# Two float16 parts and heads in pairs on the halves of TensorE's rows, in a full attention over 2048 keys

### Which function is being tuned?

```python
x = x + attn_a(layernorm(x))     # 16 heads, 44 keys at fixed offsets per token
x = x + ffn(layernorm(x))        # 8 groups of 512 tokens, two linear maps with no function between
# the third sub-layer, b = 2, l = 2048, H = 16, DH = 16:
qkv = (layernorm(x) @ Wqkv).reshape(b, l, 3, H, DH); q, k, v = ...
q = q * cos + rotate_half(q) * sin;  k = k * cos + rotate_half(k) * sin
scores = einsum('bqhd,bkhd->bhqk', q, k) * DH ** -0.5
attn = softmax(scores, axis=-1)
x = x + einsum('bhqk,bkhd->bqhd', attn, v).reshape(b, l, d) @ Wo
x = x + ffn(layernorm(x))
```

### What does the change do?

It does the following.

- q and k are written as two float16 parts instead of three bfloat16 parts. The stack has three products, 48 rows, and two rows for the negative maximum: 50 rows in place of 99. To keep float16 in range, a power of two for q and for k is worked out once from the weights ("norm") and put on the columns of Wqkv, and the exponential's scale is read from a register that undoes it.
- Even heads of a group lie on rows 0 to 49, odd heads on rows 64 to 113. Two score matmuls in a row thus use different halves of TensorE's rows and write different banks.
- A unit of the maximum is now 128 queries by 512 keys of two heads, with one matmul on each half, in place of 128 queries by 1024 keys of one head. VectorE still reduces 128 x 1024 elements per unit.
- In a key tile the order becomes: two scores, unit, two scores, unit, four value matmuls, which are still those of the key tile before.
- One step of ScalarE ("rest") and one of VectorE per quarter of q and k leave the local stage, and two of five small VectorE steps leave the work on the maxima. The scratch of the local stage lies in other places, and TensorE's and GpSimd's loops over the iterations are written out.

```diff
-PARTS = 3
+PARTS = 2
-Q_STACK = [0, 0, 0, 1, 1, 2]
-K_STACK = [0, 1, 2, 0, 1, 0]
-KROWS = 6 * HD
+Q_STACK = [0, 0, 1]
+K_STACK = [0, 1, 0]
+KROWS = len(Q_STACK) * HD
+SROWS = KROWS + PARTS
+HALF_ROWS = P // 2
+PAIRS = GRP // 2
...
+def negative_maxima(dve, A, mx, step, taken):
+    nm, nmp = A["nm"][:, :].rearrange("p (t m) -> p t m", t=2), A["nmp"]
+    dve.tensor_reduce(nm, mx[:, :, :, :], AX_X, ALU.max, negate=True).then_inc(step, 1)
+    dve.wait_ge(step, taken + 1)
+    dve.tensor_scalar(nmp[:, 0, :, 0, :], nm, 1.0 / UNIT, None, ALU.mult).then_inc(step, 1)
+    dve.wait_ge(step, taken + 2)
+    dve.scalar_tensor_tensor(out=nmp[:, 0, :, 1, :], in0=nm, scalar=1.0 / UNIT, in1=nmp[:, 0, :, 0, :],
+                             op0=ALU.mult, op1=ALU.subtract).then_inc(step, 1)
...
-                elif what == "rest":
-                    act.wait_ge(rope_rest, j * 4 + i + 1)
-                    act.copy(parts(j, i)[:, 1, :], rope_q[:, i % 2, :]).then_inc(rope_low, 1)
...
-            def max_unit(u, taken, nq, nslot):
-                j, qt, half = unit_place(u)
-                for kc in range(2):
-                    c0 = (2 * half + kc) * CH
-                    mm = pe.matmul(ps_m[:, u % 2, kc * CH:(kc + 1) * CH],
-                                   qs[0:KROWS, bass.ds(nq, 1), j, qt * P:(qt + 1) * P].rearrange("p a t -> p (a t)"),
-                                   ks[0:KROWS, bass.ds(nslot, 1), j, c0:c0 + CH].rearrange("p a t -> p (a t)"),
-                                   start=True, stop=True)
+            def max_unit(u, taken, q, slot):
+                pe.wait_ge(m_read, taken - 1)
+                pair, tile, quarter = unit_place(u)
+                for t in range(2):
+                    rows = half(t, 0, KROWS)
+                    mm = pe.matmul(ps_m[:, u % 2, t, :], qs[rows, q, pair, tile * P:(tile + 1) * P],
+                                   ks[rows, slot, pair, quarter * CH:(quarter + 1) * CH], start=True, stop=True)
                 mm.then_inc(m_ps, 1)
...
-                pe.matmul(ps_s[:, op % SB, :],
-                          ks[0:KROWS + PARTS, bass.ds(slot, 1), j, kt * P:(kt + 1) * P].rearrange("p a t -> p (a t)"),
-                          qs[0:KROWS + PARTS, bass.ds(q, 1), j, :].rearrange("p a t -> p (a t)"),
+                rows = half(j % 2, 0, SROWS)
+                pe.matmul(ps_s[:, op % SB, :], ks[rows, slot, j // 2, kt * P:(kt + 1) * P], qs[rows, q, j // 2, :],
                           start=True, stop=True).then_inc(s_ps, 1)
...
-                    for j in range(GRP):
-                        score(x, GRP * kt + j, q, slot)
-                        if sets and sets[ahead] and j in FILL_AFTER:
-                            e = PER_TILE * kt + FILL_AFTER.index(j)
-                            max_unit((CARRY + e) % MAXU, x * MAXU + (CARRY + e), *sets[ahead])
...
-                    weigh((kt - 1) % KT, (x - 1) * SCORES + GRP * kt)
+                    score(x, GRP * kt, q, slot)
+                    score(x, GRP * kt + 1, q, slot)
+                    tile_max(x, PER_TILE * kt)
+                    if GRP * kt + 2 == ROWS_AT and x < ITERS:
+                        bank_free(x, ROWS_AT)
+                        max_rows(x, ROWS_AT % SB)
+                    score(x, GRP * kt + 2, q, slot)
+                    score(x, GRP * kt + 3, q, slot)
+                    tile_max(x, PER_TILE * kt + 1)
+                    if y * KT + kt >= LAG:
+                        weigh((y * KT + kt - LAG) // KT, (kt - LAG) % KT)
...
-                        act.activation(pr[:, kt % 4, j, :], ps_s[:, op % SB, :], ACT.Exp, scale=HD ** -0.5).then_inc(p_ready, 1)
-                        if n == 4 and not first:
+                        act.activation(pr[:, kt % 4, j, :], ps_s[:, op % SB, :], ACT.Exp, scale=exp_scale).then_inc(p_ready, 1)
+                        if n == 5 and not first:
```

More of the change, by code:

```diff
@@ L13 @@
 F32 = mybir.dt.float32
-BF16 = mybir.dt.bfloat16
+F16 = mybir.dt.float16
+U32 = mybir.dt.uint32
 ALU = mybir.AluOpType
@@ L343, in local_stage @@
[L343 to L348, removed]
+        qparts = sb("qparts", [P, 2, PARTS, CH], F16)
@@ new lines, in local_stage @@
+        nrm = sb("nrm", [P, 2], F32)
+        bound = sb("bound", [P, 2], F32)
+        factor = sb("factor", [P, 2], F32)
+        both = sb("factors", [P, 1], F32)
+        vb = sb("vb", [P, TILES, H, SLOT], F32)
+        ks, qs, mx0, mx1, nm, nmp, nmt, identb, escale = (
+            A[n] for n in ("ks", "qs", "mx0", "mx1", "nm", "nmp", "nmt", "identb", "escale"))
+        fold_room = ks[:, 0, :, :].rearrange("p a t -> p (a t)").bitcast(F32)
+        vr = ks[:, 1:HG, :, :].rearrange("p g a t -> p (g a t)").bitcast(F32).rearrange("p (k n) -> p k n", k=VRING)
@@ new lines, in local_stage @@
+        qT = qs[:, 0:2, :, :].rearrange("p n a t -> p (n a t)").bitcast(F32).rearrange("p (k n) -> p k n", k=KC)
+        q_room = qs[:, 2:, :, :].rearrange("p n a t -> p (n a t)").bitcast(F32)
+        kT = q_room[:, 0:4864].rearrange("p (k n) -> p k n", k=KC)
+        v64 = q_room[:, 4864:6912].rearrange("p (k c n) -> p k c n", k=TILES, c=KC)
+        room = sb("room", [P, 16384], F32)
+        rope_a = room[:, 0:512]
+        rope_b = room[:, 512:1024]
+        prod_d = room[:, 1024:4096].rearrange("p (k n) -> p k n", k=RING)
@@ L576, in ahead_load @@
             def ahead_load(n):
[L577 to L581, removed]
+                t, i = n % 2, n // 2
+                rows = slice(HALF_ROWS * t + HD * i, HALF_ROWS * t + HD * (i + 1))
+                pool.dma_start(ks[rows, 0, :, :], D["k_d"][K_STACK[i], :, t:GRP:2, CH:CH + T]).then_inc(ahead_ld, 16)
             def ahead_q(n):
@@ L624, in ahead @@
             def ahead(u):
-                x, head, tile, kc = ahead_place(u)
+                x, t, m, kc = ahead_place(u)
+                pair, tile = m // TILES, m % TILES
+                rows = slice(HALF_ROWS * t, HALF_ROWS * t + KROWS)
                 if u == 0:
@@ L631, in ahead @@
                 need(pe, ahead_read, u - 2)
-                pe.matmul(PS[:, AHEAD_BANKS[u % 3], :], qs[0:KROWS, x, head, tile * P:(tile + 1) * P],
-                          ks[0:KROWS, 0, head, kc * CH:(kc + 1) * CH], start=True, stop=True).then_inc(ahead_ps, 1)
+                pe.matmul(PS[:, AHEAD_BANKS[u % 3], :], qs[rows, x, pair, tile * P:(tile + 1) * P],
+                          ks[rows, 0, pair, kc * CH:(kc + 1) * CH], start=True, stop=True).then_inc(ahead_ps, 1)
             def products(j, s):
@@ L795, in step @@
                     act.dma_start(D["bc_d"][i + 1].unsqueeze(0), bc[:, :]).then_inc(fold_stored, 16)
+                elif what == "norm" and i == 0:
+                    act.wait_ge(late_ld, 32)
+                    for m in range(2):
+                        squares = a0[:, 4 * m:4 * m + 4, :].rearrange("p h t -> p (h t)").rearrange("p (k n) -> p k n", k=KC)
+                        act.activation(squares, wqkv_b[:, :, m * C:(m + 1) * C], ACT.Square,
+                                       accum_out=nrm[:, m:m + 1]).then_inc(nrm_sb, 1)
+                elif what == "norm":
+                    act.wait_ge(nrm_ps, 1)
+                    act.activation(bound[:, :], PS[:, L_BANK, 0:2], ACT.Sqrt, scale=float(C * C)).then_inc(bound_sb, 1)
                 elif what == "h_center":
@@ L923, in step, with after @@
-                    dve.wait_ge(nm_step, 4)
-                    dve.tensor_tensor(nmp[:, 2, :], nmr[:, :], nmp[:, 1, :], ALU.subtract).then_inc(nm_step, 1)
+                    negative_maxima(dve, A, mx0, nm_step, 0)
                 elif what == "ahead_rows":
                     dve.wait_ge(nmt_ps, 1)
-                    dve.tensor_copy(nmt[:, :], PS[0:PARTS * 16, SC_BANK, 0:P // 2].bitcast(BF16)).then_inc(nmt_sb, 1)
+                    dve.tensor_copy(nmt[:, :], PS[0:PARTS * 16, SC_BANK, 0:P // 2].bitcast(F16)).then_inc(nmt_sb, 1)
+                elif what == "norm":
+                    def after(n):
+                        dve.wait_ge(factor_step, n)
+                    dve.wait_ge(bound_sb, 1)
+                    dve.tensor_scalar(bound[:, :], bound[:, :], 2.0 ** -40, 2.0 ** 60, ALU.max, ALU.min).then_inc(factor_step, 1)
+                    after(1)
+                    power = bound[:, :].bitcast(U32)
+                    dve.tensor_scalar(power, power, EXPONENT, None, ALU.bitwise_and).then_inc(factor_step, 1)
+                    after(2)
+                    dve.tensor_scalar(bound[:, :], bound[:, :], 1.0 / TOP, None, ALU.mult).then_inc(factor_step, 1)
+                    after(3)
+                    dve.reciprocal(factor[:, :], bound[:, :]).then_inc(factor_step, 1)
+                    after(4)
+                    dve.tensor_tensor(both[:, :], factor[:, 0:1], factor[:, 1:2], ALU.mult).then_inc(factor_step, 1)
+                    after(5)
+                    dve.tensor_scalar(both[:, :], both[:, :], HD ** 0.5, None, ALU.mult).then_inc(factor_step, 1)
+                    after(6)
```

(151 more changed lines are left out.)

217 lines of the change are left out of this document (88 added, 129 removed).

### What did one profiled run look like?

The page is one execution under the profiler, slowest core; times in us unless marked ns, Lnnn a source line. Parts: engine busy times, 40 slices in busy tenths (PEclk is TensorE's granted clock), DMA queues, the critical chain, the costliest instruction groups (busy, mean ns, idle before and its releaser), DMA issues. The chain is left out here.

```text
span 2386.1 us, 48158 instructions
## 1 busy us (share of the span) xinstructions
PE 2279.3 (96%) x14400; PEld 858.3 (36%) x14400; DVE 1923.3 (81%) x2283; ACT 1562.7 (65%) x3606; POOL 778.6 (33%) x1019
## 2 busy tenths in 40 slices
PE   7899999999978699999999999999999999999988
PEld 5344545545434222333333333333333333333233
DVE  4787998999868588888888888888888888888546
ACT  0356666766633277777777777777777777777831
POOL 2699999999941142020020020020000000051200
PEclk9999999999988699999999999999999999999999
DMA  8365666675674295040050050050000000030221
GB/s 283 105 144 120 151 143 166 145 174 122 156 158 104 81 108 72 18 60 3 12 66 3 12 65 4 11 64 5 6 17 5 3 20 4 4 111 25 75 94 53
DMA packets 235187, 177.17 MB, mean 74 GB/s; under 512 B 153286, under 2 KB 204822, under 8 KB 235078
## 3 DMA queue, kind: packets, MB, share of 16 engines
q1 hardware_dynamic: 199132, 113.20, 20.2%
q0 software_dynamic: 16480, 43.52, 11.5%
q10 hardware_dynamic: 19472, 19.12, 2.5%
HBM read 110.29 MB, written 48.31 MB: 66 GB/s over the span
## 5 line engine op out<-in xcount | busy, mean ns | idle before, releaser
L1359 ACT ACTIVATE pr<-ps_s 128x512 f32<-128x512 f32 x2048 | 1114.3, 598 | 333.3 <-PE ps_s L1286 309.1
L1373 DVE TENSOR_REDUCE mx<-ps_m 128x1 f32<-128x1024 f32 x980 | 1154.2, 1219 | 218.5 <-PE ps_m L1257 212.4
L1286 PE MATMUL ps_s<-qs,ks 99*128 (+1 forms) x2048 | 701.9, 382 | 22.2 <-SPq L1158 12.9
L1257 PE MATMUL ps_m<-ks,qs 96*128 (+1 forms) x1960 | 585.9, 379 | 0.3 <-issue 0.2
L1295 PE MATMUL ps_o<-pr,vg 128*32 128x512 f32 x4096 | 545.5, 605 | 0.2
L557 POOL TENSOR_TENSOR qs<-ks 128x512 f32<-128x512 f32 x336 | 420.0, 1283 | 71.3 <-ACT ks L807 51.2
L1286 PEld LDWEIGHTS ps_s<-qs,ks 99*128 (+1 forms) x2048 | 195.5, 96 | 655.1 <-issue 425.6
L1200 POOL DMA_DIRECT2D vg<-vb_d x24 | 19.7, 820 | 1152.1 <-PE ps_o L1295 1075.8
L1257 PEld LDWEIGHTS ps_m<-ks,qs 96*128 (+1 forms) x1960 | 190.0, 98 | 173.7 <-issue 10.2
L882 DVE TENSOR_TENSOR ks<-PSa,ks 128x512 f32<-128x512 f32 x368 | 234.2, 678 | 13.5 <-PE PSa L648 11.6
L648 PE MATMUL PSa<-ks,sj 128*32 128x512 f32 x736 | 195.1, 603 | 9.4 <-POOL qs L557 4.8
(11 more groups left out here) (190 smaller groups left out, 2005.9 us busy)
## 6 DMA issues: line engine op xcount, KB each, us to landing
qs<-skew SPq DMA_DIRECT2D x128, 208.0 KB, 4.2
ks<-k_d POOLq DMA_DIRECT2D x48, 256.0 KB, 9.2
qs<-q_d POOLq DMA_DIRECT2D x180, 64.0 KB, 9.0
skew<-attn SPq DMA_DIRECT2D x64, 164.0 KB, 4.3
tail_room<-in_W SPq DMA_DIRECT2D x32, 256.0 KB, 3.4
tail_room<-in_W2T SPq DMA_DIRECT2D x32, 256.0 KB, 4.3
vb_d<-vb SPq DMA_DIRECT2D x8, 1024.0 KB, 6.2
qs<-ks SPq DMA_DIRECT2D x26, 256.0 KB, 6.4
```

What stands on the lines that cost most here:

```text
L1257: mm = pe.matmul(ps_m[:, u % 2, kc * CH:(kc + 1) * CH], qs[0:KROWS, bass.ds(nq, 1), j, qt * P:(qt + 1) * P].rearrange("p a t -> p (a t)"), ...
L1286: pe.matmul(ps_s[:, op % SB, :], ks[0:KROWS + PARTS, bass.ds(slot, 1), j, kt * P:(kt + 1) * P].rearrange("p a t -> p (a t)"), qs[0:KROWS + ...
L1359: act.activation(pr[:, kt % 4, j, :], ps_s[:, op % SB, :], ACT.Exp, scale=HD ** -0.5).then_inc(p_ready, 1)
L1373: dve.tensor_reduce(mx[:, j * TILES + qt, half:half + 1], ps_m[:, u % 2, :], AX_X, ALU.max).then_inc(m_read, 1)
```

### What were the times without the change?

| | |
|---|---|
| median of three runs | 2386.79 us (2386.57 to 2387.79) |
| the profiled execution | 2386.1 us |
| PE, TensorE matmul, busy | 2279.3 us (96%) |
| DVE, VectorE, busy | 1923.3 us (81%) |
| ACT, ScalarE, busy | 1562.7 us (65%) |
| POOL, GpSimd, busy | 778.6 us (33%) |

### Faster or slower?

New time over old: 0.9635, so faster.

The changed kernel takes 2299.57 us (2291.27 to 2308.63, four runs) against 2386.68 us (2380.55 to 2387.79, four runs): a ratio of 0.9635, with a 95% interval of 0.9606 to 0.9664. It is faster, by 87 us of the 174 us that the prediction summed up.

A forecast was written before the change was run, and what follows sets the result against it. The prediction took VectorE to replace TensorE as the limit of the full attention, at about 2.50 us per key tile instead of 2.83. It summed 2387 - 164 - 10 = 2213 us, with a range of 2165 to 2310 us.

The forecast's parts named there:

- the 174 us that the prediction summed up: Whole kernel: 164 us from shorter key tiles in the full attention and 10 us from the local stage.
- TensorE was the limit, and the halves overlap: Full attention: TensorE sets the pace; pairing on row halves cuts eight matmuls from 1.84 to about 0.95 us.
- VectorE as the new limit, with 0.1 us for hand-overs, 2.50 us per key tile: Full attention: two reductions 2.36 us, small steps 0.05 and hand-overs 0.1 make about 2.50 us per key tile, saving 164 us.
- The local stage 10 us shorter: Local stage: one ScalarE step and one VectorE step fewer per quarter of q and k, counted as 10 us.
- Nothing for the last key tiles: End of the full attention: savings counted only for the 31 of 32 iterations that make maxima.
- The clock as the way to a slower kernel: Full attention: TensorE busy about 78%; at half clock 3.9 us per key tile, kernel about 2900 us; slower chance 0.07.

### Why was the prediction right in direction and range, and where its sum was wrong?

**TensorE was the limit, and the halves overlap: right.** The prediction said that the eight score and maximum matmuls, 1.84 us per key tile, would become four pairs on the two halves of the rows, about 0.95 us in all. A pair does take 0.22 to 0.23 us, where each matmul took that before. The 0.95 us were not reached: the third score stands without a partner and the fourth waits for its bank, so that it is 1.61 us until the values start. With every such matmul contracted over rows 0 to 113, so that none could overlap, the 490 key tiles that make maxima took 1411.8 us, against 1314.2 us in the changed kernel and 1403.4 us in the kernel before. The overlap is the cause of the gain (2386.68 to 2299.57 us); the fewer parts, the smaller steps and the new order by themselves gave this stretch nothing.

**VectorE as the new limit, with 0.1 us for hand-overs, 2.50 us per key tile: wrong.** This is the step that failed. The average key tile takes 2.68 us. The stretch with maxima was to become 164 us shorter and became 89 us shorter, which is 75 of the 87 us between the forecast of 2213 us and the measured 2299.57 us. The rest lies in the local stage and in the last key tiles (below). With half of each of VectorE's reductions left out, the kernel took 2299.64 us, so VectorE does not set the pace. The main cause of the missing half is a loop through TensorE's order and three score banks: first score to exponential 0.43 us, exponential to the fourth score 0.65 us, fourth score over the second unit (the last two maximum matmuls of the key tile) to the values 0.53 us, values 1.00 us, together 2.61 us, and 1.1 us more per iteration of 16 key tiles. The exchange of the fourth score and the second unit alone shortened it by 0.22 us and brought the kernel to 2206.02 us. The prediction had named the three banks and the block of values, but gave them a guess in place of adding the steps around the loop. That the measured time still lies in the range of 2165 to 2310 us, 10 us from its end, is owed to the width of the range and not to the sum.

**The local stage 10 us shorter: not borne out.** The first reduction of the full attention starts 4.1 us earlier in the profiled execution. Between the profiles of kernels with the same local stage this start varies from 823.5 to 836.7 us, so even the 4.1 us is not resolved.

**Nothing for the last key tiles: not so in this execution.** The key tiles behind the last maximum, to which the prediction gave no change, took 62.1 us instead of 55.3 us in the profiled execution, with the clock at 0.50 in the last 20 us. With half of each reduction left out, the same key tiles had 1.00 and took 55.8 us.

**The clock as the way to a slower kernel: it came in the last 20 us only, but it was near.** The prediction feared a granted clock of 0.50 when TensorE has idle time. In the changed kernel it is busy for 89% of the stretch from 1000 to 1800 us and keeps 1.00. Nor does it take idle time: with all score and maximum matmuls on rows 0 to 49, TensorE was busy for all of 1000 to 1400 us and was still granted 0.50, and the kernel took 3660.3 us. What the condition is stays open. The Trainium skill, in "TensorE: Matmul & The Clock Gate", Part 1, says that the clock is set by how busy the engine has been, with 2.4 GHz for a busy one. The run with 400 of 400 us busy at 0.50 differs from that, if busy is read as the profile's busy time, and the measurement decides.

### What carries over to other kernels?

When a change frees the limiting engine, the next limit need not be the engine with the next highest sum. Before forecasting it, follow one buffer around: from the instruction that fills a bank, over its reader, to the next writer of that bank and to everything that stands ahead of the first filler again in the same queue, and add the steps. Here work that nothing waits for at once (the second unit) belonged into the stretch where the queue waited, and moving it there took the kernel from 2299.57 to 2206.02 us, as much as the change itself had given.

### What did the runs show of the hardware that was not expected?

- Row halves overlap almost fully. At a granted clock of 0.50 (1.2 GHz) two float16 matmuls of 512 columns take 0.40 to 0.43 us on two halves and 0.83 to 0.85 us on one.
- Less work on TensorE can cost time through its clock. With the values made for half of the queries only, the granted clock was 0.50 instead of 1.00 and the kernel took 2612.13 instead of 2299.57 us, with TensorE busy for 399.5 of 400 us. With all scores and maxima on one half of the rows it was also 0.50 (busy for 400 of 400 us), and with every score and maximum matmul over rows 0 to 113 it was 1.00 (busy for 397 of 400 us).
- The clock can differ between executions of the same matmuls. Once the maxima are done, it falls in the last 20 us of the changed kernel's full attention, where the kernel before kept 1.00 (stretches of the changed kernel):

```profile
2168.00:2178.00 10.00, 8.11 (x53) 1.91 (x56) 4.52 (x5) 8.70 (x18) 7.74 (x13) 1.00 0.68 193
2178.00:2188.00 10.00, 8.48 (x44) 1.34 (x36) 0.00 (x0) 7.21 (x14) 0.00 (x0) 0.74 0.33 118
2188.00:2200.00 12.00, 11.21 (x44) 1.62 (x44) 3.50 (x3) 6.20 (x12) 0.00 (x0) 0.50 0.16 60
```

That is where the last key tiles lost their 6.8 us in the profiled execution. The kernel with half of each reduction left out makes the same matmuls there. In its profile the clock was 1.00, and they took 55.8 us (2137.4 to 2193.2):

```profile
2160.00:2198.00 38.00, 30.34 (x181) 7.38 (x180) 11.39 (x11) 28.63 (x56) 8.69 (x14) 1.00 0.37 125
```

Why it fell in one and not in the other is not shown.
